# A layout of copied chunks, the place of the picks, the gate and the last weights in a selective scan

### Which function is being tuned?

```python
x_proj = x @ W_in
xs, z = jnp.split(x_proj, 2, axis=-1)
delta, Bv, Cv = xs @ W_delta, xs @ W_B, xs @ W_C
deltaA = jnp.exp(jnp.einsum('bld,dn->bldn', delta, A))
deltaB = jnp.einsum('bld,bln->bldn', delta, Bv)

def step(state, inp):
    dA_i, dB_i, x_i, C_i = inp
    state = dA_i * state + dB_i * x_i[:, None, :]
    y = jnp.einsum('bdn,bn->bd', state, C_i)
    return (state, y)
...
y = y * jax.nn.silu(z)
return y @ W_out
```

### What does the change do?

The copied chunks lie in `crossed` with the token place i outermost, so that the weights of a pick are 128 neighbouring columns; ScalarE's copy writes them with a stride. The crosses of a batch are spread over 9 channels instead of 11, and the picks are issued in fours, one group at each of the places 10 to 13, instead of eights at 11 and 12. VectorE's gate of a batch stands two scans later. The chunks use the banks 1 and 0 in the other order, and the mix collects in bank 1. `w_mix` and `w_mix_late` are made on GpSimd behind the memsets that wait for the first layer norm, not at the start of the sampling. Behind the last scans TensorE first sums four late channels, then picks, mixes three batches, and sums the rest.

```diff
@@ buffers
+        out_rows = sb("out_rows", [128, (BATCHES + 1) * C])
...
-        out_rows = region("conv", (BATCHES + 1) * C)
@@ cross_upto: how many crosses are done behind channel i of a batch
-                return min(32 * CHUNKS, 32 * CHUNKS * (i + 1) // 11)
+                return min(32 * CHUNKS, 32 * CHUNKS * (i + 1) // 9)
@@ GpSimd
+            pool_e.wait_ge(ln_out, 1)
+            pool_e.memset(c_placed, 0.0).then_inc(cross_zeroed, 1)
+            pool_e.memset(crossed, 0.0).then_inc(cross_zeroed, 1)
+
             pool_e.wait_ge(rows_ready, 1)
             pool_e.wait_ge(blocks_ready, 1)
             pool_e.tensor_tensor(w_mix[:, :].rearrange("p (b m c) -> p b m c", b=BATCHES, c=C),
...
-            pool_e.wait_ge(ln_out, 1)
-            pool_e.memset(c_placed, 0.0).then_inc(cross_zeroed, 1)
-            pool_e.memset(crossed, 0.0).then_inc(cross_zeroed, 1)
@@ ScalarE, copy_cross
-                to = crossed[:, pair * SEQ:(pair + 1) * SEQ].rearrange("p (s q n) -> p s q n", s=2, q=PAIRS)
-                act.activation(to[:, side, :, 0:BATCH * STEP],
-                               bank(k % 2)[:, 0:PAIRS * BATCH * STEP].rearrange("p (q n) -> p q n", q=PAIRS),
+                to = crossed[:, pair * SEQ:(pair + 1) * SEQ].rearrange("p (i s q c) -> p s q c i", i=STEP, s=2, q=PAIRS)
+                act.activation(to[:, side, :, 0:BATCH, :],
+                               bank((k + 1) % 2)[:, 0:PAIRS * BATCH * STEP].rearrange("p (q c i) -> p q c i", q=PAIRS, i=STEP),
                                ACT.Copy).then_inc(cross_copied, 1)
@@ VectorE, behind scan e
-                if e >= BATCH + 12 and (e - 12) % BATCH == 0 and (e - 12) // BATCH <= BATCHES - 1:
-                    gate_batch((e - 12) // BATCH - 1)
+                if e >= 2 * BATCH and e % BATCH == 0:
+                    gate_batch(e // BATCH - 2)
@@ TensorE, cross
-                    if k == 0 and b:
+                    if k == 1 and b:
                         pe.wait_ge(batch_gated, b)
...
-                ins = pe.matmul(bank(k % 2)[quad(c), q * BATCH * STEP:(q + 1) * BATCH * STEP],
+                ins = pe.matmul(bank((k + 1) % 2)[quad(c), q * BATCH * STEP:(q + 1) * BATCH * STEP],
@@ TensorE, pick
-            def pick(b, pair):
-
-                pe.wait_ge(cross_copied, CHUNKS * b + 3 + pair)
-                mine = crossed[:, pair * SEQ:(pair + 1) * SEQ].rearrange("p (m i) -> p m i", i=STEP)
-                for i in range(STEP):
+            def pick(b, pair, places):
+
+                pe.wait_ge(cross_copied, CHUNKS * b + CHUNKS)
+                for i in places:
+                    at = (pair * STEP + i) * 128
                     ins = pe.matmul(bank(0)[:, pair * 128:(pair + 1) * 128].rearrange("p (x i) -> p x i", i=STEP)[:, :, i],
-                                    mine[:, :, i], ident.rearrange("p (x i) -> p x i", i=STEP)[:, :, i],
+                                    crossed[:, at:at + 128], ident.rearrange("p (x i) -> p x i", i=STEP)[:, :, i],
                                     start=True, stop=True)
-                ins.then_inc(pick_done, 1)
+                if i == STEP - 1:
+                    ins.then_inc(pick_done, 1)
...
-            mix = bank(4).rearrange("p (h s w r) -> p s w h r", h=HALVES, s=2, w=8)
+            mix = bank(1).rearrange("p (h s w r) -> p s w h r", h=HALVES, s=2, w=8)
@@ TensorE, in the loop over channels
-                    if b < BATCHES - 1 and 11 <= i <= 12:
-                        pick(b, i - 11)
+                    if b < BATCHES - 1 and i >= 10:
+                        pair, two = divmod(i - 10, 2)
+                        pick(b, pair, range(STEP // 2 * two, STEP // 2 * (two + 1)))
@@ TensorE, behind the loop
-            for pair in range(2):
-                pick(BATCHES - 1, pair)
-
             pe.wait_ge(chosen_ready, 2)
             pe.matmul(bank(3)[:, 0:HW], zero_bf[:, 0:128], zero_bf[:, 0:HW], start=True, stop=False)
             for e in range(LAST, DI - 2):
+                if e == DI - 4:
+                    for pair in range(2):
+                        pick(BATCHES - 1, pair, range(STEP))
+
+                    pe.matmul(bank(1), zero_bf[:, 0:128], zero_bf[:, :], start=True, stop=False)
+                    for b in range(BATCHES - 1):
+                        mix_batch(b)
                 pe.wait_ge(prod_ready, e - LAST + 1)
                 for q in range(PAIRS):
                     add_late(e, q)
 
-            pe.wait_ge(scanned, DI - 1)
-            pe.matmul(bank(4), zero_bf[:, 0:128], zero_bf[:, :], start=True, stop=False)
-            for b in range(BATCHES - 1):
-                mix_batch(b)
```

More of the change, by code:

```diff
@@ L493, in _ @@
             act.wait_ge(rows_done, 1)
-            act.activation(out_rows, bank(0)[:, 0:(BATCHES + 1) * C], ACT.Copy).then_inc(rows_ready, 1)
+            act.activation(out_rows[:, :], bank(0)[:, 0:(BATCHES + 1) * C], ACT.Copy).then_inc(rows_ready, 1)
             hats(1)
@@ L789, in _ @@
                 ins = dve.tensor_tensor(t2[:, half * HW:(half + 1) * HW], t1[:, half * HW:(half + 1) * HW],
-                                        bank(4)[:, half * HW:(half + 1) * HW], ALU.add)
+                                        bank(1)[:, half * HW:(half + 1) * HW], ALU.add)
                 if half:
@@ L1187, in _ @@
             for half in range(HALVES):
-                ins = pe.matmul(bank(4)[:, half * HW:(half + 1) * HW], w_mix_late[:, half * 128:(half + 1) * 128],
+                ins = pe.matmul(bank(1)[:, half * HW:(half + 1) * HW], w_mix_late[:, half * 128:(half + 1) * 128],
                                 gate_late, start=False, stop=half == 1)
```

### What did one profiled run look like?

The page is one execution under the profiler, slowest core; times in us unless marked ns, Lnnn a source line. Parts: engine busy times, 40 slices in busy tenths (PEclk is TensorE's granted clock), DMA queues, the critical chain, the costliest instruction groups (busy, mean ns, idle before and its releaser), DMA issues.

```text
span 345.4 us, 5943 instructions
## 1 busy us (share of the span) xinstructions
PE 277.1 (80%) x2370; PEld 160.6 (46%) x2370; DVE 244.0 (71%) x190; ACT 219.1 (63%) x326; POOL 172.6 (50%) x103
## 2 busy tenths in 40 slices
PE   8887999998884445696787697579787998788983
PEld 3345777774530001344643393237556753236630
DVE  1179999961489999999499949997799513115731
ACT  1065777764579999999599968997656201435441
POOL 1515000000628999999599977997699400000000
PEclk9998999999996555868576855976589599999999
DMA  6200000000030000000000000000000000000001
GB/s 195 78 2 0 2 0 2 2 4 0 2 83 9 0 0 1 2 2 1 0 2 2 2 0 0 2 3 1 2 2 2 0 2 0 12 18 0 0 0 30
DMA packets 2506, 4.00 MB, mean 12 GB/s; under 512 B 687, under 2 KB 1712, under 8 KB 2480
## 3 DMA queue, kind: packets, MB, share of 16 engines
q1 hardware_dynamic: 2216, 3.45, 3.4%
q10 hardware_dynamic: 264, 0.20, 0.2%
HBM read 2.59 MB, written 0.26 MB: 8 GB/s over the span
## 4 chain that ended last, share of the span: by engine, by line
PE 46%; issue 20%; DVE 14%; POOL 9%; ACT 4%; DMA 4%; SPq 0%; DVEq 0%; ACTq 0%; POOLq 0%
PE ps L983 9%; POOL pool L443 9%; PE ps L1120 8%; DVE pool L768 6%; PE ps L993 5%; PE ps L1087 3%; PE ps L917 2%; DVE pool L274 2%; DMA pool<-x_dram 2%; PE ps L1127 2%; PE ps L1228 2%; PE ps L1297 2%; PE ps L1031 2%; ACT pool L558 1%; PE ps L1065 1%
## 5 line engine op out<-in xcount | busy, mean ns | idle before, releaser
L768 DVE TENSOR_TENSOR_SCAN pool<-ps,pool 128x1024 f32<-128x1024 f32 x63 | 143.4, 2286 | 2.9 <-POOL pool L443 1.3
L443 POOL TENSOR_TENSOR pool<-pool 128x1024 f32<-128x1024 f32 x58 | 134.8, 2350 | 17.6 <-ACT pool L558 15.4
L1087 PE MATMUL ps<-pool,picks 96*128 96x512 bf16 x120 | 52.2, 530 | 41.5 <-DVE pool L768 41.5
L564 ACT ACTIVATE ps<-ps,a_cols 128x1020 f32<-128x1020 f32 x64 | 69.4, 1085 | 10.3 <-DVE pool L745 8.4
L558 ACT ACTIVATE pool<-ps 128x1024 f32<-128x1024 f32 x58 | 59.2, 1021 | 17.2 <-PE ps L1087 15.5
L505 ACT ACTIVATE pool<-ps 128x1024 f32<-128x1024 f32 x36 | 35.0, 1021 | 16.4 <-PE ps L983 16.4
L1109 PE MATMUL ps<-pool 128*32 128x112 f32 x1024 | 44.2, 316 | 1.2 <-ACT pool L544 1.2
L274 DVE TENSOR_TENSOR pool<-pool 128x2048 f32<-128x2048 f32 x18 | 42.6, 2404 | 1.6 <-ACT pool L486 1.2
L1109 PEld LDWEIGHTS ps<-pool 128*32 128x32 f32 x1024 | 31.8, 132 | 25.0 <-issue 23.6
L1087 PEld LDWEIGHTS ps<-pool,picks 96*128 96x128 bf16 x120 | 8.8, 115 | 66.8 <-DVE pool L768 66.0
L983 PE MATMUL ps<-cst,pool 128*128 128x128 f32 x288 | 36.7, 281 | 3.1 <-DVE pool L274 2.1
(11 more groups left out here) (165 smaller groups left out, 263.9 us busy)
## 6 DMA issues: line engine op xcount, KB each, us to landing
pool<-ssm_w_dram SPq DMA_DIRECT2D x1, 896.0 KB, 8.8
pool<-pool SPq DMA_DIRECT2D x12, 64.0 KB, 2.0
pool<-offset_w_dram SPq DMA_DIRECT2D x1, 576.0 KB, 6.6
cst<-const_dram SPq DMA_DIRECT2D x1, 426.0 KB, 7.2
pool<-x_dram SPq DMA_DIRECT2D x2, 128.0 KB
pool<-conv_w_dram SPq DMA_DIRECT2D x1, 144.0 KB, 7.1
pool<-w_up_dram SPq DMA_DIRECT2D x2, 64.5 KB
out_dram<-pool SPq DMA_DIRECT2D x1, 128.0 KB
```

What stands on the lines that cost most here:

```text
L443: pool_e.tensor_tensor(dbx[e % 3], bx, delta_wide[n % 2], ALU.mult).then_inc(pool_dbx_ready, 1)
L564: act.activation(decay[:, :, 1:HW], decay[:, :, 1:HW], ACT.Exp, scale=a_cols[:, PER * g + j:PER * g + j + 1]).then_inc(da_ready, 1)
L768: dve.tensor_tensor_scan(state[e % RING], slot(e), dbx[e % 3], 0.0, ALU.mult, ALU.add)\
L1087: ins = pe.matmul(slot(e)[:, column_half(c)], picks[:, j * 128:(j + 1) * 128], stack[0:96, g * SEQ + c * BANK:g * SEQ + (c + 1) * BANK], s ...
```

### What were the times without the change?

| what | before |
| --- | --- |
| time, median of 3 runs (lowest to highest) | 345.2 us (344.88 to 347.12) |
| the profiled execution: time, span | 347.23 us, 345.4 us |
| TensorE busy, VectorE, ScalarE, GpSimd | 277.1, 244.0, 219.1, 172.6 us |
| scan L768 on VectorE, 63 times | 2286 ns each |
| input product L443 on GpSimd, 58 times | 2350 ns each |
| ScalarE in each channel: L564, L558, L566 | 1085, 1021, 168 ns |
| sampling product L274 on VectorE, 18 times | 2404 ns each |
| chain that ended last, by engine | TensorE 46%, issue 20%, VectorE 14%, GpSimd 9%, ScalarE 4%, DMA 4% |

### What happened to the run time?

Faster: a run takes 4.0% less time than it did.

The changed kernel took 332.72 us (median of 4 runs, 331.8 to 339.45) against 346.16 us for the kernel before beside it (4 runs): a ratio of 0.9601, 95% interval 0.9539 to 0.9663, so 4.0% faster. The profiled execution has a span of 330.9 us where the one before had 345.4.

The account below looks back on a forecast made before the run. VectorE was taken to pace the scan loop, and TensorE to be busy without a gap behind the last scan. Terms -12 - 3 - 1.3 + 0.2 + 2 gave about -14 us: 331 us, between 326 and 337.

Parts of the forecast that it names:

- About 12 us of the gates' wait were to come back: Scan loop: of 13.9 us VectorE idles over four gates, about 12 us come back, the last gate's share being small.
- one of three reasons: Scan loop: gate two scans later, picks one channel earlier in fours, and contiguous weights together finish picks before the gate asks.
- 2 us were to be lost on ScalarE: Scan loop: ScalarE, nearly full each channel, has less room without pauses, and nine channels carry the crosses: 2 us charged.
- its way to a slower kernel: ScalarE's strided copies take 2 us instead of 0.535, adding some 23 us, about 354 us; chance of slower 0.03.
- The 32 pick entries behind the loop were to take 3 us less: Behind the last scan: 32 contiguous picks cost about 3.8 us, perhaps 5.5, instead of 7.42; 3 us taken as saved.
- the 5.5 that the prediction allowed for: Behind the last scan: the 32 contiguous picks cost perhaps 5.5 us at a lower clock.
- The new order of the tail was to move work only: Behind the last scan: the new order alone only moves work within a full TensorE; no term in the sum.
- Moving the weights was to give 1.3 us: Two weight products on GpSimd lie over a VectorE product of 3.93 us, mean 2.40; moving them gives about 1.3 us.
- At their new place the weights were to cost 0.2 us: Before the placing copies GpSimd idles 5.07 us against 5.21 us of new work, so about 0.2 us is lost.
- the sum: Whole kernel: -12 - 3 - 1.3 + 0.2 + 2, about -14 us, giving 331 us.
- its two terms: Weight products: about 1.3 us gained by moving them, about 0.2 us lost at their new place.

### Why the time fell, and where the prediction held

The prediction was 331 us with a range of 326 to 337; the kernel took 332.72 us, 4.0% less than before.

The main cause is that two things were done together: the picks were cut from two groups of eight into four groups of four (with it the crosses fill nine channels instead of eleven), and VectorE's gate was moved two scans later. With just these two, the loop fell from 164.5 to 154.6 us and the kernel took 338.61 us, 2.1% less than before. Neither does it by itself as far as the runs show. With the gate moved alone the kernel took 350.34 us: the 13.3 us that VectorE had waited at three gates came back as 14.3 us of waits of the scans, since a spread behind eight strided picks reaches ScalarE and GpSimd too late. With the gate put back in the finished kernel it took 345.27 us: each gate waited 2.8 us for its last picks again, and the loop took 166.0 us instead of 156.6.

- About 12 us of the gates' wait were to come back: right, all 13.3 us of the loop did. The prediction named the neighbouring weights as one of three reasons, and that step failed for the loop: the gates stopped waiting without them too, and with the old layout in place the loop took 154.6 us, 1.9 us less than in the finished kernel. During the picks of the finished kernel's loop TensorE runs at a granted clock of 0.50, 1.2 GHz, and there an entry costs 0.216 us with neighbouring weights and 0.22 with strided ones. With the new layout as the only change, the clock was higher in some of the picks (0.81 in the first eight), the gates' wait fell to 7.1 us, and the loop gained 2.9 us.
- Of that, 2 us were to be lost on ScalarE: the mechanism was right, the term too small. The scans' own idle time rose by 5.2 us, from 2.9 to 8.1. With the gate and the fours alone, and copies of 535 ns, it was 5.9 us: so about 3 us come with the fuller channels of TensorE and ScalarE, and about 2 with the copies, which the stride lengthened from 535 to 948 ns. The prediction had a longer copy only as its way to a slower kernel, and there at 2 us.
- The 32 pick entries behind the loop were to take 3 us less, at 0.12 us each or a little more: right. They took 3.75 us, 0.117 each, and the tail fell by 4.1 us; with the old layout put back it took 3.3 us more. Here the clock was at its upper level when the picks ran, and that is where the layout pays: strided entries take 0.22 to 0.23 us at either level. At the lower level the 32 would have taken 6.9 us, an estimate from the 0.216 us of the loop, not the 5.5 that the prediction allowed for.
- The new order of the tail was to move work only: this step failed. With the old order and the gate and the fours alone the tail took 19.0 us; with the new order, the old layout and otherwise the finished kernel it took 15.5. The two differ besides only in the bank of the mix and in the place of the weights, whose work was long done. In the old order TensorE idled 1.71 us for the last copied chunk, and 48 entries of the late channels then took 5.35 us behind the picks, at a granted clock of 0.50; in the new order 32 of them run in that pause, in 1.94 us at 1.00 in the finished kernel. Against the kernel before, whose first picks did not wait for all four chunks, the order and that wait together gave 0.8 us.
- Moving the weights was to give 1.3 us: right in kind, too small. The three sampling products beside them fell from 8.82 to 6.69 us, and the stage up to the first scan from 84.5 to 81.2 us; moved alone, the weights made the kernel 0.6% faster (0.2 to 1.0%). The traces of kernels with the weights at the old place come out at 84.5 or 83.1 us. In the 84.5 us trace TensorE waits 2.15 us for the held-up product, and its granted clock from 28 to 38 us is 0.83; in an 83.1 us trace it waits as long, with a clock of 1.00. So 1.9 us are the held-up products, and 1.4 go with the clock in some executions; in all four traces with the weights moved it was 1.00 there, and whether the move keeps it up is not shown.
- At their new place the weights were to cost 0.2 us: nothing was lost. The products that had taken 5.21 us took 2.97 there. Two products of VectorE beside them grew from 1.35 to 1.71 us, but VectorE waited for TensorE behind them anyway.

That the sum came out so close is in part luck. In the traces the loop gave 7.9 us where -12 and +2 make 10, and the part behind the mix cost 1.0 us that the sum did not have; the sampling gave 2.2 us more than its two terms, and the tail 1.1 us more.

On the weights, the Trainium skill says on the page "SBUF — State Buffer", section "SBUF: two separate sides", that VectorE and GpSimd share one pair of ports to SBUF, that a VectorE operation with two SBUF inputs and a GpSimd operation that reads SBUF exclude each other, and that the one that comes second blocks. The traces agree in direction: both sides got faster when they were parted, 8.82 to 6.69 us on VectorE and 5.21 to 2.97 us on GpSimd.

On strides, a note in the same page's section "Door 1: The DMA port swizzle (why `[64,N]` ≈ `[32,N]`)" says that an access that leaves a 16-byte line of SBUF pays a penalty. The runs agree in direction: ScalarE's copy with 512 bytes between neighbours took 948 ns and not 535, and weights 32 bytes apart took 0.23 us an entry and not 0.117 at the upper clock; at the lower clock the two hardly differ, 0.22 and 0.216 us.

Of the 1.0 us by which the part behind the mix was longer in the profile after, 0.6 is one group of eight matmuls, 3.43 us at a granted clock of 0.55 and 2.79 at 1.00 before. The three kernels with the new order of the tail lie at 63.05 to 63.42 us there, the five with the old one at 61.64 to 62.07; whether the order causes it is not shown.

### What carries over to other kernels?

A wait is removed only if the work behind it fits: before moving the consumer later, add up the producer's work in the channels between, and spread it until each channel holds less than the pace-setting instruction; here the later gate alone made the kernel slower, and with the gate at its old place the fours left the loop as long as before. A layout moves cost from the reader to the writer, so price both: with the strided copy on the busiest engine of the loop and the cheaper read on an engine at its lower clock, the finished kernel's loop lost nearly 2 us by the layout and only its tail gained, 3.3 us. A small helper instruction on GpSimd can cost the critical path when it lies beside a two-input VectorE instruction; a place ahead of a wait that VectorE has anyway was free here.

### What was unexpected of the hardware?

Weight loads with a stride of 32 bytes are not paced by TensorE's clock: an entry took 0.23 us at a granted clock of 1.00 and 0.22 at 0.50, while neighbouring weights took 0.117 and 0.216. So a stride in the weights costs twice at the upper level and next to nothing at the lower.

The granted clock fell while TensorE had no gap: with the old layout put back in the finished kernel, TensorE was busy with picks alone from 257.9 us on, and the granted clock of three successive stretches was 1.00, 0.72 and 0.50. Each of these entries loads 128 columns of weights and streams 16. With neighbouring weights the 32 entries ran at 1.00 for their 3.75 us, and the clock fell behind them, to 0.60 over the next 4.28 us. That the picks draw it down by themselves is not shown.

ScalarE's writes with 512 bytes between neighbours made a copy of 448 columns 1.8 times as long, 948 ns against 535.
